# The causal mask moved to GpSimd, O's bank freed by one copy, and the FFN weights prepared inside step 0

### Which function is being tuned?

```python
# attention, 16 heads of 32, causal, with a linear bias per head
q = layernorm(x) @ Wq_down.T @ Wq_up.T
c = layernorm(x) @ Wkv_down.T
k, v = c @ k_up[h], c @ v_up[h]
scores = q @ k.T / sqrt(32) - slope[h] * |i - j|
attn = softmax(where(i >= j, scores, -inf))
x = x + layernorm((attn @ v) @ Wo.T)
# FFN, fp4 codes with one scale per group of 128, dequantised
w_gu, w_down = dequant(gu_packed, gu_scales), dequant(dn_packed, dn_scales)
gate, up = split(layernorm(x) @ w_gu.T)          # 2 x 1408
y = (silu(gate) * up) @ w_down.T
x = x + layernorm(y / rms(y))
```

### What does the change do?

- Mask: the mask matmul stays for the heads 0 and 1 alone (`STEEP`). For the others the exponentials are taken unmasked; after four of them GpSimd sets the upper triangle of the four diagonal blocks to zero by one `affine_select` (128 x 512, fp32, in place; `keep_causal`). `values` waits for it and comes four tiles behind the exponentials instead of two.
- O's bank: ScalarE copies psO into SBUF (`o_copy`), which frees the bank; VectorE makes the high and the low part from the copy (`o_split`). The last `values` of a step comes after the remaining FFN products, not before.
- Weights: `prepare` keeps only the attention's. x of item 0 and the query weights are loaded first. The FFN's codes are decoded before the slots of step 0, and their 33 units run among its slots, four before the first slot and then one every second slot. GpSimd multiplies codes by scales, one instruction a unit; TensorE transposes; of every three units ScalarE makes the high part of two and VectorE that of one; VectorE makes all low parts. Their buffers lie where x1, stage and tb lie, so x1 of item 0 is loaded after the last unit.
- y's normalisation and last addition come one and two slots later, the first layernorm one slot earlier.

```diff
-BEHIND = 2
+LN1_SLOT = 44
+BEHIND = 4
...
+STEEP = 2
 V_FIRST = 2
+UNIT_SLOT = [-1] * 4 + [2 * k for k in range(UNITS - 4)]
+RING = 3
...
+        late = sb("late", [P, 2 * W + NSC], f32)
+        x1 = late[:, 0:NT * D].rearrange("p (a b) -> p a b", a=NT)
+        stage = late[:, NT * D:NT * D + 2 * D].rearrange("p (a b) -> p a b", a=2)
+        tb = late[:, NT * D + 2 * D:NT * D + 4 * D].rearrange("p (a b) -> p a b", a=2)
...
+        codes = late[:, 0:2 * W].bitcast(i32).rearrange("p (e w) -> p e w", e=2)
+        codes8 = late[:, 0:2 * W].bitcast(fp8).rearrange("p (e w) -> p e w", e=2)
+        sc32 = late[:, 2 * W:2 * W + NSC]
+        packed = arena[:, O0:O0 + W].bitcast(i32)
+        bits1 = arena[:, O0 + W:O0 + W + GUW].bitcast(i32)
...
-                for u in range(UNITS):
-                    pe.wait_ge(s_prep_lo, u + 1)
-                    pe.wait_ge(s_blk_v if u % 2 else s_blk_a, 4 * (u // 2) + 4)
-                    for g in range(4):
-                        ins = nc.tensor.transpose(wide_dense[u % 4][:, P * g:P * g + P], wblk[:, u % 4, g, :], id32[:, :])
-                    ins.then_inc(s_prep_mm, 1)
-                pe.wait_ge(s_prep_lo, KC + UNITS)
-                pe.wait_ge(s_raw_lo, 4)
+            def unit(u):
+                pe.wait_ge(s_blk, u + 1)
+                if u >= RING:
+                    pe.wait_ge(s_prep_lo, KC + u - RING + 1)
+                for g in range(4):
+                    ins = nc.tensor.transpose(dense[u % RING][:, P * g:P * g + P], wblk[:, u % RING, g, :], id32[:, :])
+                ins.then_inc(s_prep_mm, 1)
...
-                    nc.tensor.matmul(st_bank(e)[:, 0:wide], kst[:, h, P * kt:P * kt + P],
-                                     qst[:, h, P * kt:L], start=True, stop=False)
-                    nc.tensor.matmul(st_bank(e)[:, 0:P], idbig[:, :], tri_sb[:, :],
-                                     start=False, stop=True).then_inc(sem["st"], 1)
+                    ins = nc.tensor.matmul(st_bank(e)[:, 0:wide], kst[:, h, P * kt:P * kt + P],
+                                     qst[:, h, P * kt:L], start=True, stop=h >= STEEP)
+                    if h < STEEP:
+                        ins = nc.tensor.matmul(st_bank(e)[:, 0:P], idbig[:, :], tri_sb[:, :], start=False, stop=True)
+                    ins.then_inc(sem["st"], 1)
...
-                    pe.wait_ge(sem["exp"], val("exp", t, HG * s + HG))
+                    pe.wait_ge(sem["keep"], val("keep", t, s + 1))
...
                     for e in exp_tiles:
-                        if e % HG == (HG - 1 + BEHIND) % HG and e >= HG - 1 + BEHIND:
+                        if e % HG == HG - 1 and e >= HG + BEHIND - 1:
                             values((e - BEHIND) // HG)
+                if ffn:
+                    run(cut(NS), ALL_PRODUCTS)
                 values(NG * NT - 1)
...
-                def dequantise(u):
-                    act.wait_ge(s_bits, 7)
-                    if u >= 4:
-                        act.wait_ge(s_prep_mm, KC + u - 3)
-                    for g in range(4):
-                        src, k = block_of(u, g)
-                        nc.scalar.activation(wblk[:, u % 4, g, :].rearrange("p (j e) -> p e j", e=2), src, ACT.Copy,
-                                             scale=sc32[:, k:k + 1]).then_inc(s_blk_a, 1)
...
+            def unit(u):
+                if u % RING < 2:
+                    act.wait_ge(s_prep_mm, KC + u + 1)
+                    nc.scalar.activation(unit_dst(u, 0), dense[u % RING][:, :].rearrange("p (a b) -> p a b", a=4),
+                                         ACT.Copy).then_inc(s_prep_hi, 1)
...
-                def o_high(g):
+                def o_copy(g):
 
                     act.wait_ge(sem["pv"], val("pv", t, NT * g + NT))
-                    nc.scalar.activation(ot[:, 0, g, :], psO[:, :], ACT.Copy).then_inc(sem["oh"], 1)
+                    if g or not (isinstance(t, int) and t == 0):
+                        act.wait_ge(sem["ol"], val("ol", t, g))
+                    nc.scalar.activation(oc[:, :], psO[:, :], ACT.Copy).then_inc(sem["oh"], 1)
...
+            def decode():
+                dve.wait_ge(s_raw_hi, 4)
+                nc.vector.scalar_tensor_tensor(wo[:, 1, :, :].rearrange("p a b -> p (a b)"), raw[:, 9 * D:13 * D], S_W,
+                                               wo[:, 0, :, :].rearrange("p a b -> p (a b)"),
+                                               ALU.mult, ALU.subtract).then_inc(s_raw_lo, 1)
+                dve.wait_ge(s_w4, 64)
+                ts = nc.vector.tensor_scalar
...
+            def unit(u):
+                bank_ = dense[u % RING][:, :].rearrange("p (a b) -> p a b", a=4)
+                if u % RING == 2:
+                    dve.wait_ge(s_prep_mm, KC + u + 1)
+                    nc.vector.tensor_scalar(unit_dst(u, 0), bank_, 1.0, None, ALU.mult).then_inc(s_own_hi, 1)
+                    dve.wait_ge(s_own_hi, u // RING + 1)
+                else:
+                    dve.wait_ge(s_prep_hi, KC + 2 * (u // RING) + u % RING + 1)
+                nc.vector.scalar_tensor_tensor(unit_dst(u, 1), bank_, 1.0, unit_dst(u, 0),
+                                               ALU.mult, ALU.subtract).then_inc(s_prep_lo, 1)
...
-                def o_low(g):
+                def o_split(g):
 
                     dve.wait_ge(sem["oh"], val("oh", t, g + 1))
-                    nc.vector.scalar_tensor_tensor(ot[:, 1, g, :], psO[:, :], 1.0, ot[:, 0, g, :],
+                    link(t, nc.vector.tensor_scalar(ot[:, 0, g, :], oc[:, :], 1.0, None, ALU.mult))
+                    linked(t)
+                    nc.vector.scalar_tensor_tensor(ot[:, 1, g, :], oc[:, :], 1.0, ot[:, 0, g, :],
                                                    ALU.mult, ALU.subtract).then_inc(sem["ol"], 1)
...
-                            if slot == down_done(i) + 3:
+                            if slot == down_done(i) + 4:
...
+            def unit(u):
+                pool.wait_ge(s_bits, 13)
+                if u >= RING:
+                    pool.wait_ge(s_prep_mm, KC + u - RING + 1)
+                src, scales = unit_src(u)
+                nc.gpsimd.tensor_tensor(wblk[:, u % RING, :, :].rearrange("p g (j e) -> p e g j", e=2), src,
+                                        scales.unsqueeze(1).unsqueeze(3).broadcast_to([P, 2, 4, 64]),
+                                        ALU.mult).then_inc(s_blk, 1)
...
+                def keep_causal(s):
+                    pool.wait_ge(sem["exp"], val("exp", t, HG * s + HG))
+                    diagonal = prob_of(s)[:, :, 0:P]
+                    nc.gpsimd.affine_select(out=diagonal, in_=diagonal, compare_op=ALU.is_ge, fill=0.0, base=0,
+                                            pattern=[[0, HG], [1, P]], channel_multiplier=-1).then_inc(sem["keep"], 1)
...
+                if isinstance(t, int) and t == 0:
+                    for u in range(RING):
+                        unit(u)
+                for slot, (low_tiles, exp_tiles) in enumerate(SLOTS):
+                    if isinstance(t, int) and t == 0:
+                        for u in range(RING, UNITS):
+                            if max(0, UNIT_SLOT[u - RING]) == slot:
+                                unit(u)
+                    for e in exp_tiles:
+                        if e % HG == 1 and e > 1:
+                            keep_causal(e // HG - 1)
```

More of the change, by code:

```diff
@@ L91, in cut, with units_of @@
     return F_FIRST + int(todo * sum(PER_SLOT[:slot]) / sum(PER_SLOT) + 0.5)
+def units_of(slot):
+    return [u for u in range(UNITS) if UNIT_SLOT[u] == slot]
 def done(products):
@@ new lines, in layer_program @@
+        WBLK0 = HT0 + 4 * NG * L // 2
+        bits2 = arena[:, WBLK0:WBLK0 + GUW].bitcast(i32)
+        wblk = arena[:, WBLK0:WBLK0 + RING * D].rearrange("p (r a b) -> p r a b", r=RING, a=4)
+        raw = wgu[:, :, :, :].rearrange("p a b c -> p (a b c)").bitcast(f32)
+        raw_wqd = raw[:, 0:3 * D].rearrange("p (a b) -> p a b", a=3)
+        raw_wqu = raw[:, 3 * D:6 * D].rearrange("p (a b) -> p a b", a=3)
+        raw_kup = raw[:, 6 * D:7 * D]
+        raw_vup = raw[:, 7 * D:8 * D]
+        raw_wkv = raw[:, 8 * D:9 * D].rearrange("p (a b) -> p a b", a=KC)
@@ L353, in step @@
                         transposes(c, lambda i: xin[:, i, P * c:P * c + P])
+                if isinstance(t, int) and t == 1:
+                    pe.wait_ge(s_raw_lo, 4)
+                    pe.wait_ge(s_prep_lo, KC + UNITS)
                 if ffn:
@@ L524, in step @@
                     pe.wait_ge(s_aug, 80)
+                    pe.wait_ge(sem["freev"], val("freev", t, 9))
+                    pe.wait_ge(sem["freea"], val("freea", t, 4))
+                    for u in units_of(-1):
+                        unit(u)
                 pe.wait_ge(sem["kstk"], val("kstk", t, 192))
@@ L534, in step @@
                         run(cut(slot), cut(slot + 1))
+                    if isinstance(t, int) and t == 0:
+                        for u in units_of(slot):
```

(122 more changed lines are left out.)

99 lines of the change are left out of this document (30 added, 69 removed), and 4 rows, old and new, of the table COUNTS.

### What does the profiler show before the change?

How to read it: one execution, slowest core, us unless ns; L and a number is a source line. 1 busy time by engine, 2 the same in 40 slices (tenths; PEclk the granted TensorE clock), 3 DMA queues, 4 the chain that set the end, 5 groups by cost and what they waited for, 6 DMA issues and landing times.

```text
span 2681.0 us, 40189 instructions
## 1 busy us (share of the span) xinstructions
PE 2509.6 (94%) x14268; PEld 1171.2 (44%) x14268; DVE 1487.4 (55%) x4194; ACT 1510.5 (56%) x4014; POOL 467.3 (17%) x422
## 2 busy tenths in 40 slices
PE   4569999999999999999999999999999999999978
PEld 3324444444444444444444444444444444444433
DVE  5455556474655647465564745556474655647432
ACT  4484746556474655647465564746556474655610
POOL 0001121121212112121211212121121212112122
PEclk7679999999999999999999999999999999999989
DMA  3202021121202012120201212020120202012000
GB/s 112 52 17 48 17 56 25 48 48 33 63 17 60 21 49 48 33 63 17 61 20 48 48 33 63 17 58 23 49 48 33 64 17 61 19 48 48 17 16 16
DMA packets 99563, 109.75 MB, mean 41 GB/s; under 512 B 22885, under 2 KB 73189, under 8 KB 99301
## 3 DMA queue, kind: packets, MB, share of 16 engines
q1 hardware_dynamic: 99362, 107.19, 14.7%
HBM read 39.24 MB, written 16.78 MB: 21 GB/s over the span
## 4 chain that ended last, share of the span: by engine, by line
PE 77%; ACT 8%; DVE 7%; SPq 3%; issue 2%; POOL 1%; DMA 1%; DVEq 0%; POOLq 0%
PE dense L314 55%; PE psO L508 5%; PE psO L314 3%; PE low L476 3%; PE score L493 3%; ACT arena L685 3%; PE score L476 2%; SPq L1101 2%; DVE st_ln L740 1%; PE score L495 1%; DVE xin L748 1%; ACT low L616 1%; ACT L622 1%; PE low L493 1%; ACT L685 1%
## 5 line engine op out<-in xcount | busy, mean ns | idle before, releaser
L314 PE MATMUL dense<-arena,wgu 128*128 128x512 f16 x4224 | 1002.4, 379 | 11.6 <-DVE tb L842 10.7
L314 PEld LDWEIGHTS dense<-arena,wgu 128*128 128x128 f16 x4224 | 402.7, 97 | 447.1 <-DVE tb L842 18.0
L314 PE MATMUL dense<-wdn,arena 128*128 128x512 f16 x2112 | 536.0, 380 | 2.6 <-POOL arena L1036 2.6
L960 DVE CUSTOM_DVE_ANT_0 low<-low,mmax 128x128 f32<-128x128 f32 (+3 forms) x672 | 279.2, 436 | 290.8 <-PE low L476 287.8
L685 ACT ACTIVATE arena<-score 128x512 f32<-128x512 f32 (+3 forms) x720 | 300.3, 437 | 203.4 <-PE score L495 195.9
L1036 POOL TENSOR_TENSOR arena<-tb,arena 128x512 f16<-128x512 f32 x176 | 203.4, 1155 | 1065.3 <-DVE arena L863 1065.3
L616 ACT ACTIVATE low<-low,ncol 128x128 f32<-128x128 f32 (+3 forms) x672 | 299.8, 446 | 135.6 <-DVE ncol L960 126.4
L616 ACT ACTIVATE score<-score,ncol 128x384 f32<-128x384 f32 x352 | 214.1, 608 | 169.5 <-DVE ncol L960 169.0
L960 DVE CUSTOM_DVE_ANT_0 score<-score,mmax 128x384 f32<-128x384 f32 x352 | 214.8, 648 | 107.8 <-PE score L476 103.0
L314 PEld LDWEIGHTS dense<-wdn,arena 128*128 128x128 f16 x2112 | 186.5, 98 | 166.2 <-issue 8.4
L493 PE MATMUL score<-qst,kst 128*128 128x512 f16 (+3 forms) x784 | 226.0, 306 | 9.4 <-ACT arena L685 8.4
(11 more groups left out here) (140 smaller groups left out, 3099.1 us busy)
## 6 DMA issues: line engine op xcount, KB each, us to landing
qst<-arena SPq DMA_DIRECT2D x384, 64.0 KB, 2.0
kst<-arena SPq DMA_DIRECT2D x192, 128.0 KB, 2.4
xin<-x SPq DMA_DIRECT2D x16, 1024.0 KB, 5.2
x<-x SPq DMA_DIRECT2D x64, 256.0 KB, 2.8
out<-stage SPq DMA_DIRECT2D x64, 256.0 KB, 2.0
qst<-mrow SPq DMA_DIRECT2D x96, 8.0 KB, 1.9
kst<-wo_t SPq DMA_DIRECT2D x1, 1024.0 KB, 9.1
qst<-wq_down SPq DMA_DIRECT2D x1, 768.0 KB, 4.6
```

Of the source, the lines that this page charges most:

```text
L314: ins = nc.tensor.matmul(dst, w, a, start=first and k == 0, stop=last and k == len(tt) - 1)
L960: nc.vector.tensor_tensor_reduce(out=mx_bank(k)[:, 0:wide], in0=mx_bank(k)[:, 0:wide], in1=mmax[:, L - wide:L], scale=-1.0 / S_SCORE, scal ...
```

### What were the times without the change?

| | before |
|---|---|
| median time | 2683.6 us |
| profiled execution, its time / its span | 2682.99 / 2681.0 us |
| busy: TensorE (PE) / VectorE / ScalarE / GpSimd | 94% / 55% / 56% / 17% of the span |
| mean granted TensorE clock | 0.975 |
| mask matmuls (L495) into the score banks | x784, mean 220 ns each |
| GpSimd, a 128x512 subtract (L1036) | mean 1155 ns |
| in 0 to 225 us: ScalarE 128x512 high part of a weight unit (L573) | mean 591 ns |
| in 0 to 225 us: VectorE 128x512 low part of a weight unit (L776) | mean 689 ns |

### What happened to the run time?

Faster: a run takes 4.2% less time than it did.

| | before | after |
|---|---|---|
| median time | 2684.19 us (4 runs) | 2571.33 us (2569.95 to 2573.7, 4 runs) |
| ratio to before | | 0.958, 95% interval 0.9563 to 0.9596 |
| span of the profiled execution | 2681.0 us | 2571.7 us |
| busy: TensorE / VectorE / ScalarE / GpSimd | 94 / 55 / 56 / 17% | 95 / 59 / 57 / 26% |
| mask matmuls, 64 and 8 in each of 16 steps | x1024 | x128 |

The account below looks back on a forecast made before the run. TensorE was taken to bound the kernel from about 225 us on. From 2683.6 us, 50 (mask), 15 (waits) and 40 us (start) were taken off, giving 2579 us; the forecast was 2582 us, range 2555 to 2625 us.

Parts of the forecast that it names:

- What bounds the kernel: From about 225 us on TensorE, busy nearly without a gap, is the limit; what leaves its queue comes off almost one for one.
- The mask, forecast at 50 us: Full steps: 56 mask matmuls fewer, 0.06 us each from start to start, 3.4 us a step, 50 us over 15 steps.
- The waits in front of values, forecast at 1 us a step, 15 us in all: TensorE's waits for O's low part and an exponential: 1 us of 2.2 us a step comes back, 15 us in all.
- GpSimd's select, estimated at 1.2 us, covered by four tiles: Causal select on GpSimd, 16 times a step: perhaps 1.2 us each; GpSimd has room and the four-tile lag covers it.
- The rival, a select stuck in GpSimd's order: Selects wait behind FFN work on GpSimd, each holding TensorE 0.6 us: 144 us over 15 steps, 2723 us; chance of slower 0.08.
- The side rival, scaling at 3 us a unit: Step 0: slow scaling on GpSimd, 3 us a unit, would only eat the start's gain; no chance of its own.
- The start, forecast at 40 us: Before step 1: 60 us of weight units go, earlier loads give 5 us, decoding costs 15 us, collisions 10 us; net 40 us.

### Why was the prediction right?

Forecast were 2582 us, in 2555 to 2625 us; measured were 2571.33 us, 112.9 us less than before. The main cause is work and waits taken from TensorE, which is the limit from step 1 on, busy 97% of these steps before. In the traces the 15 steps take 72.3 us less: TensorE is busy 47.6 us less, which is the 840 mask matmuls, and idle 24.7 us less. The start takes 36.8 us less.

- **What bounds the kernel.** Forecast: what is taken from TensorE's queue comes off almost one for one. It did, but not wholly: with the mask matmuls put back for all heads TensorE was busy 45.2 us more and the steps took 38.5 us more; the other 6.7 us were idle time that TensorE has less of when it has more to do.
- **The mask, forecast at 50 us.** With the mask matmuls back the kernel took 2612.32 us, so this term is worth 41 us, 38.5 us of it in the traced steps. The matmuls themselves were sized nearly right, at 0.06 us each; what the forecast left out is that shorter work uncovers other waits. The step from the row's mean of 220 ns to the 0.06 us between starts was the one that mattered: at 220 ns a matmul the term would have been 185 us. The Trainium skill, in TensorE: Matmul & The Clock Gate, section "Wait — 56ns, not 53.3ns?", gives 55.6 ns from start to start for back-to-back matmuls of 128 columns at the full clock. The trace agrees: at a granted clock of 1.00 the 840 matmuls account for 57 ns each when taken out and 54 ns each when put back.
- **The waits in front of values, forecast at 1 us a step, 15 us in all.** This term was mis-sized, too low. TensorE waited in front of `values`, the product with V, for VectorE's second read of O's bank and for exponentials, 32.9 us over the 15 steps, and in the trace after both waits are gone entirely. What the steps gained beyond the mask is 72.3 - 38.5 = 33.8 us, over twice the forecast. With only O's old handling put back the steps took 22.1 us more (the kernel 28.4 us more), and TensorE's wait for the second read of O's bank was 22.8 us. The remaining 11.7 us fall to what else the steps got: the longer lag, the last `values` behind the FFN products and y's later slots, which no run tells apart. With values only two tiles behind the kernel took 61.3 us more. I had halved both waits for no reason that a row gave; here both went whole.
- **GpSimd's select, estimated at 1.2 us, covered by four tiles.** It takes 0.68 us (mean of 240), and TensorE never waits for it in steps 1 to 15. The lag is what makes this true, not GpSimd's spare time: with a lag of two and GpSimd just as idle (busy 589 against 600 us of the 15 steps), the select held TensorE 39.9 us over the 15 steps.
- **The rival, a select stuck in GpSimd's order.** Forecast as the way to slower: a select stands behind other GpSimd work and holds TensorE. It did not come about behind the FFN work of steps 1 to 15. It did come about in step 0, behind the weight units: TensorE waits there 9.1 us, 7 times, for selects, where the same step without the units has 1.8 us of such waits. With a lag of two it was 21.5 us. The side rival, scaling at 3 us a unit, did not come about; a unit took GpSimd 1.05 us.
- **The start, forecast at 40 us.** 36.8 us in the traces; with the old start and the new steps the kernel took 2606.35 us, 35.0 us more than the new one. The parts are near the forecast, but each is off, and they cancel in part. TensorE came to the end of item 0's projections 68.9 us sooner, where 60 + 5 us was forecast; the first score tile came 28.2 us after that instead of 8.5 us, 19.7 us more, where 15 us was charged for the decoding; and step 0 took 12.4 us longer, where 10 us was charged for the units.
- **What the forecast did not see.** The decoding itself took VectorE 10.7 us. Part of the longer gap ahead of the first score tile comes from the order of loads: the change puts the bias rows (aug_q and aug_k, which carry the linear bias into the scores) ahead of Wo and the codes. In the kernel before these rows moved while the weight units were worked on. In the new one the codes wait behind them, and TensorE waits 24.6 us for the first unit. With the codes ahead of them that wait was 16.7 us and the kernel took 2562.74 us, 8.6 us less; 7.5 us of it show in the traced start.

In sum, from the traces: mask 38.5 us, the rest of the steps 33.8 us, start 36.8 us and tail 0.2 us make the 109.3 us between the two spans; forecast were 50, 15 and 40 us. The mask term was 11.5 us too high and the waits term 18.8 us too low, so that the sum came near is in part luck. Not separated by a run of its own are the longer lag without the select (four tiles against two with the mask on TensorE), the later place of the last `values`, and y's later slots.

### What carries over to other kernels?

Price a short matmul by the distance of the starts around it and not by its mean duration; on a full TensorE even 55 ns count when they come 56 times a step. When work goes from a full engine to an idle one that stands between two others, give the consumer a longer lag in the same change: here the steps lost 41.6 us without it, as much as the moved work was worth (38.5 us). Where the idle engine has other work in the same queue, look for the new hop behind it: in step 0 that cost 9.1 us even with the longer lag. When loads are put in another order, look at how many partitions each spans as well as at its size: here two slow loads of 29 partitions ahead of the others held up all that followed in the queue.

### What did the runs show of the hardware?

The bias rows are two loads of 29 partitions, 464 KB each. In the kernel before they move alone, and the view of the DMA from 42 to 86 us shows it (its first lines are 40 slices); behind it the same line from 24 to 40 us of the kernel that loads the codes first, where they move alone too:

```profile
DMA packets 67, 1.00 MB, mean 23 GB/s; under 512 B 5, under 2 KB 5, under 8 KB 5
...
q1 hardware_dynamic: 64, 0.97, 5.2%
...
q1 hardware_dynamic: 26, 0.43, 6.2%
```

1.00 MB in 44 us is 23 GB/s, in 67 packets of mostly over 8 KB; the last 8 us of this stretch are empty. In the second stretch, which they fill, 6.2% of the time of the 16 engines is in use, one of sixteen (6.25%). In the first 20 us of the kernel before the loads move 234 GB/s. The Trainium skill, in DMA: Bandwidth & Descriptors, section "Why a DMA increments its semaphore by 16 and not by 1", says that a load is spread over the largest number of engines, up to 16, that divides the outermost dimension of both its sides; 29 has no such divisor but 1, so one engine would carry each of these loads. The trace agrees with its 6.2%. That the loads behind them are held up in the meantime is shown by the issues of the two loads of codes behind them, 44.8 us against 8.9 us in the kernel before, by the larger load of codes, which landed 46.8 us after its issue and in the other order 11.5 us after it, and by the 8.6 us that the other order gave. By what mechanism the queue holds them is not shown.
